# A segment softmax's exchange between rows, by TensorE or by VectorE's 32x32 transposes, in a graph attention kernel

### Which function is being tuned?

```python
scores = jnp.einsum('ehd,ehd->eh', q[dst], k[src]) * scale
m = jax.ops.segment_max(scores, dst, num_segments=n)
ex = jnp.exp(scores - m[dst])
z = jax.ops.segment_sum(ex, dst, num_segments=n)
attn = ex / z[dst]
agg = jax.ops.segment_sum(attn[:, :, None] * v[src], dst, num_segments=n)
```

### What was edited?

The ends of the rows were turned by TensorE: two transposes to one partition of 128, scans of 128 elements in one partition, three matmuls of one column back, in two rounds between VectorE and TensorE that were spread over turns 0 and 1. Now VectorE turns them in blocks of 32 partitions, scans them on all partitions with 32 elements each, and turns them back; all chain steps stand at the end of turn 0. The step to `delta` goes by a mask and the same matmul with 128 rows. The row of the chain's masks is shorter (192 instead of 384 elements) and is loaded to all 128 partitions. In turn 2 the message multiply comes ahead of the product, as in the other turns.

```diff
-CW = 3 * P
+BK = 32
+CW = 2 * BK + P
...
-                chain = sb(ph, "chain", [1, CW])
+                chain = sb(ph, "chain", [P, CW])
...
-                            r, c = mask_d[:, bass.ds(n * MW, MW)], chain_d[bass.ds(n, 1), :]
+                            r, c = mask_d[:, bass.ds(n * MW, MW)], chain_d[bass.ds(n, 1), :].to_broadcast([P, CW])
...
-                        def chain_units(n):
+                        def chain_runs(n, par):
 
                             v.wait_ge(scT_s, n)
                             v.wait_ge(masks_in, n * 16)
-                            v.tensor_tensor_scan(run_l[:, :], masks[:, 0:P], turned[:, 0:P], begin[:, 2:3], ALU.add, ALU.max
+                            v.tensor_tensor_scan(run_l, masks[:, 0:P], turned[:, 0:P], begin[:, 2:3], ALU.add, ALU.max
                                                  ).then_inc(chain_s, 1)
                             v.tensor_tensor_scan(run_r[:, ::-1], masks[:, 1:RW][:, ::-1], turned[:, 0:P][:, ::-1], -BIG,
                                                  ALU.add, ALU.max).then_inc(chain_s, 1)
-
-                        def chain_rows(n, par):
-
-                            v.wait_ge(ends_s, n)
+                            v.wait_ge(chain_s, step(n, 2))
+                            v.transpose(ends[:, :, :], runs[:, :, 0:BK]).then_inc(chain_s, 1)
+                            wait(v, wT_s, n - 1)
+                            v.tensor_tensor(out=ex[:, 1, :], in0=run_l, in1=run_r, op=ALU.max).then_inc(chain_s, 1)
                             v.wait_ge(chain_in, n * 16)
-                            v.tensor_tensor_scan(left[0:1, par, 1:P + 1], chain[0:1, 0:P], small[0:1, 0:P], -BIG,
+                            v.wait_ge(chain_s, step(n, 3))
+                            v.tensor_tensor_scan(left[:, par, 1:BK + 1], chain[:, 0:BK], ends[:, 0, :], -BIG,
                                                  ALU.add, ALU.max).then_inc(chain_s, 1)
-                            v.tensor_tensor_scan(right[0:1, 0:P][:, ::-1], chain[0:1, P:2 * P][:, ::-1],
-                                                 small[0:1, P:2 * P][:, ::-1], -BIG, ALU.add, ALU.max).then_inc(chain_s, 1)
-                            v.wait_ge(chain_s, step(n, 2))
-                            wait(v, wT_s, n - 1)
-                            v.tensor_tensor(out=ex[:, 1, :], in0=run_l[:, :], in1=run_r[:, :], op=ALU.max).then_inc(chain_s, 1)
-
-                            old = left[0:1, 1 - par, UB:P + 1:UB]
-                            v.wait_ge(chain_s, step(n, 4))
-                            v.tensor_tensor(out=top[:, :], in0=old, in1=right[0:1, 0:P:UB], op=ALU.max).then_inc(chain_s, 1)
+                            v.tensor_tensor_scan(right[:, 0:BK][:, ::-1], chain[:, BK:2 * BK][:, ::-1],
+                                                 ends[:, 1, ::-1], -BIG, ALU.add, ALU.max).then_inc(chain_s, 1)
                             v.wait_ge(chain_s, step(n, 6))
+                            v.transpose(edges_t[:, 0, :], left[:, par, 0:BK]).then_inc(chain_s, 1)
+                            v.transpose(edges_t[:, 1, :], right[:, 1:BK + 1]).then_inc(chain_s, 1)
+                            v.transpose(edges_t[:, 2, :], left[:, par, UB:UB + BK]).then_inc(chain_s, 1)
+
+                            old = left[:, 1 - par, UB:BK + 1:UB]
+                            v.tensor_tensor(out=top[:, :], in0=old, in1=right[:, 0:BK:UB], op=ALU.max).then_inc(chain_s, 1)
+                            v.wait_ge(chain_s, step(n, 9))
+                            v.tensor_tensor(out=begin[:, :], in0=edges_t[:, :, 0], in1=not_first[:, :],
+                                            op=ALU.add).then_inc(chain_s, 1)
+                            v.wait_ge(chain_s, step(n, 10))
                             v.tensor_tensor(out=delta[:, :], in0=old, in1=top[:, :], op=ALU.subtract).then_inc(chain_s, 1)
-
-                        def chain_edges(n):
-                            v.wait_ge(cols_s, n)
-                            v.tensor_tensor(out=begin[:, :], in0=small[:, 2 * P:2 * P + 3], in1=not_first[:, :],
-                                            op=ALU.add).then_inc(chain_s, 1)
...
+                            v.tensor_tensor(out=deltas[:, :].rearrange("p (b h) -> p b h", h=BK // UB),
+                                            in0=delta[:, :].unsqueeze(1).to_broadcast([P, P // BK, BK // UB]),
+                                            in1=own_block[:, :].rearrange("p (b h) -> p b h", h=BK // UB),
+                                            op=ALU.mult).then_inc(chain_s, 1)
...
                                 mj = message(n, q)
-                                if mj and q != 2:
+                                if mj:
                                     messages(n, par, q, *mj)
                                 if has_scores(n):
                                     products(n, par, t, q)
-                                if q == 0 and has_chain(n):
-                                    chain_units(n)
-                                if mj and q == 2:
-                                    messages(n, par, q, *mj)
...
-                                if q == 1 and has_chain(n):
-                                    chain_edges(n)
...
                                 if q == 0 and has_chain(n):
-                                    chain_rows(n, b_par)
+                                    chain_runs(n, b_par)
...
                                 if has_chain(n):
-                                    if q == 0:
-                                        pe.wait_ge(chain_s, n * CK - CK + 2)
+                                    if q == 1:
+                                        pe.wait_ge(chain_s, n * CK - CK + 14)
                                         wait(pe, scale_s, n - 1)
-                                        pe.transpose(small[0:1, 0:P], run_l[:, P - 1:P], ident[:, :])
-                                        pe.transpose(small[0:1, P:2 * P], run_r[:, 0:1], ident[:, :]).then_inc(ends_s, 1)
-                                    elif q == 1:
-                                        pe.wait_ge(chain_s, n * CK - CK + 4)
-                                        for i, row in enumerate((left[0:1, 1 - par, 0:P], right[0:1, 1:P + 1],
-                                                                 left[0:1, 1 - par, UB:UB + P])):
-                                            ins = pe.matmul(small[:, 2 * P + i:2 * P + i + 1], row, ones[0:1, 0:1],
-                                                            start=True, stop=True)
-                                        ins.then_inc(cols_s, 1)
-                                        pe.wait_ge(chain_s, n * CK - CK + 8)
-                                        pe.matmul(small[:, 2 * P + H:2 * P + 2 * H], chain[0:1, 2 * P:3 * P], delta[0:1, :],
+                                        pe.matmul(small[:, 0:H], chain[:, 2 * BK:CW], deltas[:, :],
                                                   start=True, stop=True).then_inc(delta_s, 1)
```

More of the change, by code:

```diff
@@ L380, in _ @@
                     for i, (one, other) in enumerate(((2, 0), (1, 3))):
-                        v.tensor_tensor(out=chain[:, i * P:(i + 1) * P].rearrange("b (h u) -> b h u", h=H),
-                                        in0=corner[:, :, one].unsqueeze(1).to_broadcast([NB, H, UB]),
-                                        in1=corner[:, :, other].unsqueeze(1).to_broadcast([NB, H, UB]),
+                        v.tensor_tensor(out=chain[:, i * BK:(i + 1) * BK].rearrange("b (h u) -> b h u", u=UB),
+                                        in0=corner[:, :, one].unsqueeze(1).to_broadcast([NB, BK // UB, UB]),
+                                        in1=corner[:, :, other].unsqueeze(1).to_broadcast([NB, BK // UB, UB]),
                                         op=ALU.not_equal).then_inc(row_s, 1)
                     v.wait_ge(row_s, 2)
-                    v.tensor_scalar(out=chain[:, 2 * P:CW], in0=iota_f[0:NB, :], scalar1=first_drel[:, 0:1],
+                    v.tensor_scalar(out=chain[:, 2 * BK:CW], in0=iota_f[0:NB, :], scalar1=first_drel[:, 0:1],
                                     scalar2=goes_on[:, 0:1], op0=ALU.is_equal, op1=ALU.mult)
                     v.wait_ge(row_s, 4)
-                    v.tensor_scalar(out=chain[:, 0:2 * P], in0=chain[:, 0:2 * P], scalar1=-BIG, scalar2=None,
+                    v.tensor_scalar(out=chain[:, 0:2 * BK], in0=chain[:, 0:2 * BK], scalar1=-BIG, scalar2=None,
                                     op0=ALU.mult).then_inc(ch_s, 1)
                     v.wait_ge(ch_s, 1)
-                    v.memset(chain[:, 0:P:UB], -BIG)
-                    v.memset(chain[:, P + UB - 1:2 * P:UB], -BIG).then_inc(ch_s, 1)
+                    v.memset(chain[:, 0:BK:UB], -BIG)
+                    v.memset(chain[:, BK + UB - 1:2 * BK:UB], -BIG).then_inc(ch_s, 1)
             end_phase()
@@ L648, in attend @@
                 msg = sb(ph, "msg", [P, 2, 4, XW])
```

(77 more changed lines are left out.)

### What did one profiled run look like?

How to read it: one execution, slowest core, us unless ns; L and a number is a source line. 1 busy time by engine, 2 the same in 40 slices (tenths; PEclk the granted TensorE clock), 3 DMA queues, 4 the chain that set the end, 5 groups by cost and what they waited for, 6 DMA issues and landing times. The chain is left out here.

```text
span 5241.5 us, 85448 instructions
## 1 busy us (share of the span) xinstructions
PE 3920.5 (75%) x18468; PEld 3026.7 (58%) x18469; DVE 3604.3 (69%) x9276; ACT 2228.4 (43%) x5509; POOL 3405.8 (65%) x3005
## 2 busy tenths in 40 slices
PE   2696877777777677777687777777777767777759
PEld 1344555555555577667544555555555566766646
DVE  3696788888887744444377888888888844444458
ACT  0114565665655433333202665655656523333312
POOL 1216666666666288888824676766776558888857
PEclk9898899999999888888788999999999978888879
DMA  4366666666666466666635666666666456666658
GB/s 121 120 202 206 193 197 202 195 197 203 200 204 190 124 124 123 133 133 123 103 104 171 194 205 200 197 193 205 196 206 193 145 132 123 125 123 127 136 138 235
DMA packets 648439, 870.11 MB, mean 166 GB/s; under 512 B 124607, under 2 KB 476649, under 8 KB 648393
## 3 DMA queue, kind: packets, MB, share of 16 engines
q0 software_dynamic: 261248, 529.64, 41.9%
q1 hardware_dynamic: 354287, 311.94, 19.1%
q10 hardware_dynamic: 32860, 28.05, 1.8%
HBM read 738.69 MB, written 130.64 MB: 166 GB/s over the span
## 5 line engine op out<-in xcount | busy, mean ns | idle before, releaser
L768 POOL DMA_INDIRECT kv<-kv_scratch,src_u x1760 | 1825.8, 1037 | 858.9 <-issue 455.2
L1231 POOL DMA_INDIRECT sum_scratch<-ysum,dest x800 | 1257.6, 1572 | 243.5 <-issue 193.0
L1038 PE MATMUL sum_p<-msg,hot_s 128*128 128x273 f32 x3520 | 981.5, 423 | 364.0 <-DVE sums L902 363.3
L1038 PEld LDWEIGHTS sum_p<-msg,hot_s 128*128 128x128 f32 x3520 | 663.6, 198 | 629.4 <-DVE sums L902 484.0
L1026 PE MATMUL qe<-queries,hot_q 128*128 x3520 | 874.8, 393 | 34.7 <-ACT hot_q L790 20.6
L1026 PEld LDWEIGHTS qe<-queries,hot_q 128*128 128x128 f32 x3520 | 688.6, 198 | 161.4 <-issue 46.8
L877 DVE TENSOR_TENSOR prod<-qe,kv 128x1024 f32<-128x1024 f32 x440 | 536.9, 1220 | 233.2 <-DMA kv<-kv_scratch,src_u 208.2
L799 ACT ACTIVATE hot_s<-iota_f,ndrel_u 128x128 f32<-128x128 f32 x1760 | 559.7, 389 | 188.0 <-PE sum_p L1038 187.9
L892 DVE TENSOR_TENSOR msg<-kv,W 128x1024 f32<-128x1024 f32 x440 | 538.7, 1224 | 14.1 <-issue 9.7
L884 DVE TENSOR_REDUCE S<-prod 128x32 f32<-128x1024 f32 x440 | 533.2, 1212 | 4.0
L1470 PE MATMUL w_p<-xT,w_s 128*128 128x128 f32 x3200 | 479.0, 321 | 0.0
(11 more groups left out here) (228 smaller groups left out, 5608.0 us busy)
## 6 DMA issues: line engine op xcount, KB each, us to landing
drow<-drel_scratch SPq DMA_DIRECT2D x220, 256.0 KB
ea<-in_edge_attr SPq DMA_DIRECT2D x100, 512.0 KB, 5.3
srow<-in_src_rows SPq DMA_DIRECT2D x100, 512.0 KB, 5.3
kv<-kv_scratch,src_u POOLq DMA_INDIRECT x1760, 3.9
kv_scratch<-res SPq DMA_DIRECT2D x100, 256.0 KB, 2.0
hin<-h_scratch SPq DMA_DIRECT2D x154, 128.0 KB
h_scratch<-res SPq DMA_DIRECT2D x150, 128.0 KB, 1.7
masks<-mask_scratch SPq DMA_DIRECT2D x110, 128.2 KB
```

The lines of the kernel that those rows point to most:

```text
L768: g.indirect_dma_start(out=kv[:, slot, :], out_offset=None, in_=KVd, in_offset=bass.IndirectOffsetOnAxis(ap=src_u[:, par, u:u + 1], axis=0 ...
L1038: ins = pe.matmul(sum_p[i][:, 0:XW], hot_s[:, q % 2, 2 * i + u, :], msg[:, q % 2, 2 * i + u, :], start=(u == 0), stop=(u == 1))
L1231: g.indirect_dma_start(out=sum_d[r], out_offset=bass.IndirectOffsetOnAxis(ap=dest[:, k, j:j + 1], axis=0), in_=ysum[:, k, j, :], in_offset ...
```

### What were the times without the change?

| | |
|---|---|
| median of three runs | 5233.39 us (5231.94 to 5255.2) |
| profiled execution, its time and its span | 5243.27 us, 5241.5 us |
| TensorE busy, share of the span | 3920.5 us, 75% |
| VectorE busy | 3604.3 us, 69% |
| GpSimd busy | 3405.8 us, 65% |
| ScalarE busy | 2228.4 us, 43% |
| VectorE busy between 786 and 1300 us, inside an edge phase | 428.42 of 514 us |
| GpSimd busy there | 343.46 of 514 us |
| TensorE busy there, granted clock | 395.82 of 514 us, 0.98 |
| `prod` L877, `S` L884, `msg` L892, mean of one | 1220, 1212, 1224 ns |
| `sums` L902, mean of one | 435 ns |
| gather `kv` L768, mean of one | 1037 ns |

### What did the forecast say?

It took a loop of messages, gathers and first product as the bound: 23.7 us a period after the change, 0.3 to 0.5 gained; 0.3 us times 110 is 33 us, giving 5200 us, range 5115 to 5270.

### Did it help?

Change in run time: -3.5%.

The changed kernel takes 5063.64 us (median of ten runs, 5056.68 to 5078.46), beside 5251.56 us for the kernel before (ten runs): a ratio of 0.9654, with a 95% interval of 0.9632 to 0.9677 (this and every ratio below compares fast runs with fast runs measured beside them; the two medians alone give 0.9642).

A forecast was written before the change was run, and what follows sets the result against it.

The forecast's parts named there:

- the period before is 24.2 us: Two edge phases, 110 periods: each takes about 24.2 us, from the first product at 1008.34 to the one at 1032.50.
- a loop over messages, gathers and the first product, with no engine full: Edge phases: VectorE's messages free buffers, GpSimd gathers into them, the next period's first product waits for the last needed gather.
- the first product follows the last gather by 5.3 us: End of each period: the product comes 5.3 us behind the fourth gather's start, in a 9.5 us stretch left untouched.
- the chain would cost 3.8 us of VectorE where it had 3.2: VectorE, each period: shorter scans but four transposes and one multiply more; 3.8 us estimated, 4.6 in the slower case.
- the second message, moved back by the chain, would take over the bound: Edge phases: the second message ends near 8.4 us instead of 6.4, delaying its gathers; period 23.7 us, not 22.7.
- 9.2 + 9.2 + 5.3: Period by the second message's path: gathers start at 9.2 us, eight run in a row, 5.3 us of landing; 23.7 us.
- the wait for TensorE's columns, 0.9 us a period, would go: VectorE, edge phases: the change removes this wait, 37.8 us over 40 periods or 0.9 us each.
- the second layer behaves as the first: Both edge phases: one period of about 24.2 us and one gain of 0.3 us applied to all 110 periods.

### Why the forecast had the side right and the size wrong

The main cause of the 3.5%: in each of the 110 periods VectorE lost about 3 us in waits, and the change took 2 us of them away. It stood idle 208.2 us in all for gathers and 104.8 us for TensorE's columns before; it is 103.6 and 0.0 us after, against 40.9 us more of busy work. The two halves of the change were measured apart: the chain on VectorE with the old order of turn 2 took 5182.31 us (0.9873 of before), the old chain with the message first in turn 2 took 5137.68 us (0.9779). Their product, 0.9655, is the whole. A second split asks how much of it is the DMA collision told below, between a gather and a 256 KB load of destination rows. With that load asked for some 5 us later in both kernels, the old one took 5142.24 us and the changed one 5030.01 us (0.9785 and 0.9574 of before): the change is then worth 2.2%, not 3.5%. The split is rough, since the late load meets other gathers.

- **That the period is a loop over messages, gathers and the first product, with no engine full: right** for the kernel before. Moving one load, and nothing on any engine, made it 2.1% faster (5142.24 us), which a kernel bound by an engine's work would not be.
- **That the period before is 24.2 us: a little short.** It was read from one period. The mean over 49 periods of each layer is 24.5 us, and some 0.3 us more on each of 110 periods is as much as the whole gain that was forecast.
- **That the first product follows the last gather by 5.3 us whatever the change does: wrong, and this is the step that failed.** The forecast carried over, as a constant, a landing time read from one period. 1.4 us of it came from the 256 KB load, which went out 0.7 us after the gather. With this load 5.8 us after the gather and all else as before, the gather lands after 3.6 us instead of 5.0. In the changed kernel the gather comes ahead of the load, by about 2 us in 43 of 49 periods of the first layer and 23 of 49 of the second; in these it lands after 3.7 us, in the others after 5.0 to 5.1, and the mean landing fell to 3.9 and 4.4 us in the two layers. The Trainium skill, "DMA: Bandwidth & Descriptors", section "Queues, rings and completion order", says that each DMA engine takes turns between the queues that have work for it, packet by packet. The two landings, 5.0 us beside the load and 3.6 us without it, and the traffic of both queues in that stretch (0.80 MB of gathers and 0.27 MB of direct loads in 5 us) fit this; that the two share engines and take turns there, no run shows.
- **That the chain would cost 3.8 us of VectorE where it had 3.2: too dear, and the second term that failed.** In one period of each trace it takes 3.15 us in one piece, against 3.07 us before (0.69, 1.20 and 1.18 us in its three parts), because the transposes and small steps start about 0.1 us apart though each is listed with 0.12 to 0.21 us. So the gathers that the second message frees start 8.6 us after the first product, not 9.2. The Trainium skill, "VectorE: DVE Perf Modes", section "The three transpose paths", describes VectorE's transpose as separate blocks of 32x32 rather than one of 128x128; the chain uses it in that form, and one of 128x32 takes 169 to 211 ns here.
- **That the second message, moved back by the chain, would take over the bound: wrong in effect for the first layer, in part right for the second.** The path was read rightly: GpSimd does stop for the second message, and runs eight gathers from there. In the means of the first layer they start at 8.6 us, the last 9.1 us later, it lands after 3.9 us, and a waiting product starts 0.25 us after a landing: 21.8 us, under the 22.3 us that the period has without the wait before its first product. The forecast's 9.2 + 9.2 + 5.3 ended at 23.7. Of the 1.9 us between them 1.2 is the landing, 0.6 the chain and 0.1 the gathers. In the second layer the path comes to 8.7 + 9.6 + 4.7 = 23.0 us, and in the 26 of 49 periods that meet the load it does bind: the first product waits 1.6 us in them.
- **That the wait for TensorE's columns, 0.9 us a period, would go: right.** It went from 104.8 us to nothing. But it isn't all gain: with the chain alone moved, VectorE's waits for gathers grew from 208.2 to 226.7 us, and the kernel gained 1.3%, some 67 us.
- **That the second layer behaves as the first: not seen.** It gains less, 63.6 us against 109.2, as the load meets the gather in 26 of its 49 periods and in only 6 of the first layer's. Where it doesn't, the two layers have nearly the same period, 22.4 and 22.2 us. With the load late in the changed kernel the second layer's period falls from 23.30 to 22.70 us, and the time to 5030.01 us.

How much of the order's worth is the load: with the load late the two orders are 1.2% apart, with it in its old place 2.3% (both in the changed kernel). So about half goes with the collision, and the other half with the earlier start of the gathers, as far as the late load leaves them alone. Why the layers fall differently against the load is settled in part: from the second message's stop the eight gathers take 9.6 us from the first start to the last in the second layer and 9.1 us in the first, which brings the last one nearer to the load. What makes them slower there stays open; no run was made for it.

### What carries over to other kernels?

Where a stage waits for a DMA, the landing time read from the trace belongs to the moment at which it was issued: list what else goes out near it before the time is carried over to a new schedule (here a load 0.7 us behind the gather cost it 1.4 us, one 2 us behind 0.1 us), and try moving the load that has slack, which is an edit of one line (here 2.1% of the old kernel and 0.8% of the new). Then look which gather it meets in its new place. A mean can hide this: look whether the periods fall into two kinds. Work that moves from a round trip between engines onto the busy engine can be cheap when its steps are short and follow each other without a wait (here 0.4 us more of VectorE a period, for 0.95 us less of waiting). And two changes that each remove another wait of one loop can be read apart with two runs, one for each alone; the worth so found holds for that schedule only, as the order's 2.3% became 1.2% when one load moved.

### What did the runs show that was not expected?

- One direct load of 256 KB delays an indirect gather of another queue by how near it goes out: 0.7 us after the gather's start the mean landing was 5.0 us, about 2 us after it 3.7 us, 2.4 us after it 4.0 us, 5.8 us after it 3.6 us, 0.4 us ahead of it 4.8 us and 1.5 us ahead of it 4.1 us.
- A wait can move a load. With the message first and the old chain, VectorE stood idle some 0.8 us a period for the weights (91.2 us in all), and the load behind its last product went out 0.7 us later in the period. With the gather 1.0 us earlier this took the two apart. What the wait alone was worth, no run shows.
- The chain's mask row, copied to 128 partitions (96 KB instead of 1.5 KB a period), left no mark on the gathers as a whole: between 500 and 1500 us the DMA engines moved 221 GB/s instead of 199, and the median landing of all gathers was 3.8 us instead of 3.9. No run took the copy away alone.
